# Last expert layer: one 512-column product spreads the combination weights of two units that lie 16 apart

**Profile.** One profiled execution on the slowest core, in us unless ns is written; L12 is line 12 of the kernel. 1 busy time (PEld: TensorE's weight loads), 2 busy tenths in 40 slices (PEclk: granted clock), 3 DMA queues, 4 the chain that ended last, 5 costly groups with the idle time before them and its releaser, 6 DMA issues. The chain is left out here.

```text
span 274.3 us, 4823 instructions; the slowest of 8 cores (272.5 to 274.3 us)
## 1 busy us (share of the span) xinstructions
PE 250.1 (91%) x1665; PEld 188.1 (69%) x1665; DVE 174.9 (64%) x421; ACT 145.2 (53%) x272; POOL 131.6 (48%) x192
## 2 busy tenths in 40 slices
PE   1698889889999899999978999999999999799996
PEld 1544655556557568878755677789989895599894
DVE  1529573685421689999985695878858562481663
ACT  4530353536483474445633856765647556469910
POOL 9632979678941039980062278547866500000000
PEclk9999999999999999999999999999999999999999
DMA  5484131402200042300010800000000000000000
GB/s 129 153 256 102 24 131 42 153 2 79 86 3 0 0 155 76 97 0 1 2 39 20 307 1 0 1 2 0 2 2 2 0 2 0 2 0 2 1 0 19
DMA packets 6055, 13.02 MB, mean 47 GB/s; under 512 B 1808, under 2 KB 3472, under 8 KB 5904
## 3 DMA queue, kind: packets, MB, share of 16 engines
q1 hardware_dynamic: 6032, 12.72, 15.2%
HBM read 12.59 MB, written 0.13 MB: 46 GB/s over the span
## 5 line engine op out<-in xcount | busy, mean ns | idle before, releaser
L614 ACT ACTIVATE cau_pT<-ps 128x512 f32<-128x512 f32 (+1 forms) x48 | 24.4, 528 | 29.7 <-PE ps L508 29.3
L672 DVE TENSOR_REDUCE cau_negmax<-ps 128x2 f32<-128x256 f32 (+3 forms) x32 | 25.6, 821 | 12.2 <-PE ps L484 12.1
L1186 DVE CUSTOM_DVE_ANT_0 ps<-ps,rel_diag 128x512 f32<-128x512 f32 x32 | 22.3, 700 | 15.4 <-PE ps L900 14.0
L1090 ACT ACTIVATE rel_probs<-ps,rel_negmax 128x512 f32<-128x512 f32 x32 | 21.9, 689 | 11.7 <-DVE rel_negmax L1186 11.1
L1095 ACT COPY rel_pT<-ps 128x512 f32<-128x512 f32 x31 | 18.1, 583 | 11.8 <-PE ps L981 11.8
L1480 PE MATMUL ps<-h_hi,up_hi 128*128 128x512 f32 (+1 forms) x68 | 24.0, 353 | 0.0
L1868 POOL TENSOR_TENSOR up_lo<-raw,up_hi 128x512 fp32r<-128x512 f32 (+1 forms) x18 | 23.1, 1283 | 1.4
L1481 PE MATMUL ps<-h_lo,up_hi 128*128 128x512 f32 (+1 forms) x68 | 23.0, 338 | 0.0
L1482 PE MATMUL ps<-h_hi,up_lo 128*128 128x512 f32 (+1 forms) x68 | 23.0, 338 | 0.0
L981 PE MATMUL ps<-const,rel_probs 128*128 128x128 f32 x128 | 19.2, 274 | 0.1
L67 PE MATMUL ps<-idle 128*128 128x256 bf16 x124 | 17.6, 273 | 1.6 <-DVE ln_modulated L342 1.2
(11 more groups left out here) (303 smaller groups left out, 676.1 us busy)
## 6 DMA issues: line engine op xcount, KB each, us to landing
raw<-in_up SPq DMA_DIRECT2D x8, 512.0 KB, 3.8
down<-in_down SPq DMA_DIRECT2D x1, 2176.0 KB, 9.8
wqk<-in_wqk SPq DMA_DIRECT2D x2, 512.0 KB, 5.7
raw<-in_down SPq DMA_DIRECT2D x2, 512.0 KB, 3.5
wmod<-in_wmod SPq DMA_DIRECT2D x2, 384.0 KB, 5.9
const_own<-in_own SPq DMA_DIRECT2D x1, 522.0 KB, 4.1
raw<-in_pe SPq DMA_DIRECT2D x1, 512.0 KB, 3.6
raw<-in_wp SPq DMA_DIRECT2D x1, 512.0 KB, 4.2
```

Of the source, the lines that this page charges most:

```text
L614: act.activation(pT[:, (g * HG + h) % NPT, kind * T:kind * T + w], exp_bank(n)[:, 0:w], ACT.Exp).then_inc(exp_ready, 1)
L672: ve.tensor_reduce(negmax[:, i, col:col + QW + 1:QW], ps[:, first:first + 2, 0:(i + 1) * P], AX_X, ALU.max, negate=True).then_inc(max_read ...
L1090: act.activation(probs[:, n % 2, i, :], S(i), ACT.Exp, bias=negmax[:, n, i:i + 1], scale=-1.0).then_inc(exp_ready, 1)
L1186: ve.tensor_tensor_reduce(S(i), S(i), diag_of(n, i), -1.0, -NEG, ALU.add, ALU.min, negmax[:, n, i:i + 1]).then_inc(max_ready, 1)
```

**Timings so far.**

| what | value |
|---|---|
| time, median of 3 (lowest to highest) | 276.37 us (276.18 to 277.61) |
| span of the profiled execution, slowest core | 274.3 us |
| spans of the 8 cores | 272.5 to 274.3 us, granted clock 1.000 on all |
| PE busy, whole span | 250.1 us (91%) |
| PE busy, 240.0 to 251.2 us | 11.20 of 11.20 us |
| PE busy, 255.3 to 271.7 us | 16.34 of 16.40 us |
| DVE busy, 255.3 to 271.7 us | 9.70 of 16.40 us |
| ACT busy, 255.3 to 271.7 us | 6.15 of 16.40 us |
| `combine` (L1670) | 32 products of 128x256 |
| `select` (L1944) | 8 GpSimd casts, 4.9 us, from 168.9 to 203.6 us |
| PE busy, 188 to 215 us (attention) | 26.93 of 27.00 us |

**Computes.**

```
tidx, tw = _route(xf, router_w, correction_bias)      # 8 of 64 experts per token, weights tw
combine = zeros((T, E)).at[arange(T)[:, None], tidx].add(tw)
def body(acc, ew):
    wu, wd, c = ew
    return (acc + c[:, None] * (relu2(xf @ wu) @ wd), None)
routed, _ = scan(body, zeros_like(xf), (up_w, down_w, combine.T))
shared = relu2(xf @ shared_up_w) @ shared_down_w
return routed + shared                                # relu2(a) = relu(a)**2
```

**Modification.** The 64 experts are cut into two halves of 32. The router's stack now holds high and low parts of one half in 64 rows and those of the other half in the next 64, so the turn takes four transposes to 64 partitions where it took two to 128, and `CT` is 64 x 512 (half, token) instead of 128 x 256. A step's two routed units are now 16 units apart (m-1 and m-1+16) instead of neighbours, so one product of 512 columns with one block of `select` serves both. `select` has 32 experts and 64 rows in use, made by 4 casts. The first router (not grouped) is left as it was.

```diff
     def turn(self, pe):
         pe.wait_ge(self.stacked, 2)
-        for t in range(self.NT):
-            tr = pe.transpose(self.bank[:, t * P:(t + 1) * P], self.stack[:, t, :].bitcast(F32), self.k["ident"])
+        rows = P // self.halves_of_experts
+        for half in range(self.halves_of_experts):
+            for t in range(self.NT):
+                at = (half * self.NT + t) * P
+                tr = pe.transpose(self.bank[0:rows, at:at + P], self.stack[:, t, half * rows:(half + 1) * rows].bitcast(F32), self.k["ident"])
         tr.then_inc(self.turned, 1)
...
-        copy(self.CT[:], self.bank[:, 0:self.NT * P]).then_inc(self.ready, 1)
+        n = self.halves_of_experts
+        copy(self.CT[:], self.bank[0:P // n, 0:n * self.NT * P]).then_inc(self.ready, 1)
...
-        ve.tensor_copy(stack[:, :, 0:E], comb[:]).then_inc(self.stacked, 1)
+        if self.grouped:
+
+            parts = stack[:].rearrange("p t (half s e) -> p t half s e", half=2, s=2)
+            high, low, whole = parts[:, :, :, 0, :], parts[:, :, :, 1, :], comb[:].rearrange("p t (half e) -> p t half e", half=2)
+        else:
+            high, low, whole = stack[:, :, 0:E], stack[:, :, 64:64 + E], comb[:]
+        ve.tensor_copy(high, whole).then_inc(self.stacked, 1)
         ve.wait_ge(self.stacked, 1)
-        ve.tensor_tensor(stack[:, :, 64:64 + E], comb[:], stack[:, :, 0:E].bitcast(F32), ALU.subtract).then_inc(self.stacked, 1)
+        ve.tensor_tensor(low, whole, high.bitcast(F32), ALU.subtract).then_inc(self.stacked, 1)
...
-        CT = sb("CT", [P, TQ], F32R)
+        CT = sb("CT", [P // 2, 2 * TQ], F32R)
...
+        unit = lambda m, q: q if m == 0 else NSH + m - 1 + q * (STEPS - 1)
...
-                    u = 2 * m + q
+                    u = unit(m, q)
...
             def combine(m):
                 wait_past(pe, hidden_ready, m - 2)
-                for q in range(2):
-                    e = 2 * (2 * (m - 1) + q)
-                    mm = pe.matmul(C(m)[:, side(q)], select[:, e:e + 2, :].rearrange("p e i -> p (e i)"), CT[:], start=True, stop=True)
-                mm.then_inc(comb_ready, 1)
+                e = 2 * (m - 1)
+                pe.matmul(C(m), select[0:P // 2, e:e + 2, :].rearrange("p e i -> p (e i)"), CT[:], start=True, stop=True).then_inc(comb_ready, 1)
...
-        select1 = sb("select1", [P, E1, P // 2], F32R)
+        select1 = sb("select1", [P, E1 // 2, P // 2], F32R)
...
-                for e in range(0, E1, 8):
+                for e in range(0, E1 // 2, 8):
                     select_experts(pool, e)
                     yield
```

More of the change, by code:

```diff
@@ L1337, in __init__ @@
         self.stacked, self.turned, self.ready = sem("stacked"), sem("turned"), sem("ready")
+        self.halves_of_experts = 2 if grouped else 1
     def zero(self, pool):
@@ L1724, in _ @@
             router.zero(pool)
-COMMON = (("ident", P), ("causal", P), ("future", P), ("neg_lo_q", 1), ("neg_lo_k", 1), ("one_row", 1), ("experts", E1))
+COMMON = (("ident", P), ("causal", P), ("future", P), ("neg_lo_q", 1), ("neg_lo_k", 1), ("one_row", 1), ("experts", E1 // 2))
 FLAGS = (("early", 1), ("late", 1), ("scale_early", 1), ("scale_late", 1))
@@ L1985, in common_constants @@
         "neg_lo_q": -1.0 * (part == 1), "neg_lo_k": -1.0 * (part == 2) + one_row,
-        "one_row": one_row, "experts": (i % E1 == np.arange(E1)[None, :]),
+        "one_row": one_row, "experts": (i % (E1 // 2) == np.arange(E1 // 2)[None, :]),
     }
```

**Predicted.** TensorE was taken to set the time in the last expert stage. Merged products -0.15 us and added transposes +0.22 us sum to about +0.1 us, forecast as no change: 276.4 us, between 275.8 and 277.1 us.

**Outcome.** New time over old: 1.0204, so slower.

| | before | after |
|---|---|---|
| time, median | 276.96 us (276.18 to 277.61, 4 executions) | 282.88 us (282.17 to 312.94, 4 executions) |
| ratio after / before | | 1.0204, 95% interval 1.0175 to 1.0232 |
| time of the profiled execution | not listed | 282.17 us |
| its span, slowest core | 274.3 us | 280.4 us |
| last expert stage in the chain of waits, from the router's projection to the last addition | 271.68 - 239.37 = 32.31 us | 277.66 - 239.72 = 37.94 us |

The one execution of 312.94 us fell in a slower state of the chip in which the cores of one die run at a lower clock; the ratio leaves it out. The other three take 282.65 us in the mean, against 276.93 us before: the kernel is 5.7 us slower, and 5.6 us of that lie in the last expert stage.

What follows compares the result with a forecast made beforehand.

Steps and rivals of the forecast that it cites:

- TensorE bounds the stage: Last expert stage: the chain of waits stays on TensorE from the router's projection to the last down product, only short gaps.
- Two combination products of 256 columns held TensorE for 0.23 us a step, and the one of 512 columns was to hold it for 0.23 us too: Each step of the last expert stage: one 512-column product replaces two of 256, both 0.23 us; halved rows don't shorten passage.
- The term of the sum: Merged combination product over 16 steps of the last expert stage: at most 0.15 us gained, entered as -0.15 us.
- The saving of 0.01 us per step: Combination product in each step: gain of at most about 0.01 us, allowing for rounding of the profile's rows.
- Two more transposes for up to 0.22 us: Turn of the router's result, same TensorE path: two added transposes cost up to 0.22 us.
- The copy to `CT` without a wait: Before the first `combine`: copy takes about 0.69 us, not 0.43, ending about 252.38 us; load at 252.59 us before, 0.22 later after.
- VectorE's multiplication comes just in time, which might take back half of the gain: Steps of the last expert stage: VectorE's multiplication is only just ready for the next step, so half the gain may go.
- Four casts fewer on GpSimd: In the attention, where TensorE is busy nearly without a break: four casts fewer bring little.
- The rival named for a slower kernel: Steps: single 64-row product holds TensorE 0.39 us, not 0.23; 16 x 0.16 = 2.5 us more, 278.9 us; slower over 0.5%: 0.04.

**Why the prediction was wrong.**

The prediction was no change: 276.4 us, range 275.8 to 277.1 us, with a chance of 0.04 for a kernel slower by over 0.5%. Measured were 282.88 us against 276.96 us, ratio 1.0204.

**The main cause.** The change halves the rows that the combination product works on, from 128 to 64, while every product around it keeps 128. At each change from one row count to the other, so on both sides of the product, the next weight load started only as the product ahead was ending (0.07 us before its end, where it had been 0.26 to 0.38 us), and TensorE lost about 0.19 us. That makes 30 changes, of which 28 are felt. Two kernels with the products of two steps side by side, one on 64 rows with 16 changes and one on 128 rows with none, give 0.196 us for each change; 28 of them would be 5.5 us, and the stage lost 5.4 us. With the product put back on 128 rows, half of them zeros, and all else as changed, the kernel took 1.0014 times the time of before (interval 0.9984 to 1.0045), and a step (this product and four down products) 1.10 us instead of 1.49 us. With the 64 rows kept and the 512-column product cut into two of 256 columns it stayed slow (1.0177), so the width has no part in it. With the 64-row products of two steps side by side, which leaves 16 changes, it took 1.0082, though the order alone is worth about 0.5 us of that gain. That the change of row count costs this time is shown, for 64 rows among 128. That the 0.19 us are the load's own time is read from the like size (183 to 190 ns) and was not tested; what the array does in that time no run shows.

The Trainium skill states, in TensorEngine Tiling (Array Packing), Key Properties, that "Changing tiling mode (not just tile) drains the TensorE". The traces agree if a product with 64 weight rows counts as another mode than one with 128: loads stop for 0.33 us ahead of the 64-row one and for 0.24 us behind it, each until the product ahead is all but out, and between two 64-row products they don't.

**TensorE bounds the stage: right.** It was held throughout the steps, before (16.34 of 16.40 us) and after (19.36 of 19.36 us). That is why the lost time went into the result, but for two of the 30 changes, which fell where TensorE waited for VectorE anyway.

**Two combination products of 256 columns held TensorE for 0.23 us a step, and the one of 512 columns was to hold it for 0.23 us too: here it failed.** The 0.23 us came from a 512-column product of the first expert layer, which has 128 weight rows and stands among products of 128 rows. The prediction asked of the step from 128 to 64 rows only whether it would shorten the passage, and not what it would do to the products beside it. The product itself does hold the engine 0.23 us, as the second of two side by side shows (0.66 us for both). But as it stands in the kernel it takes 0.43 us, and the down products behind it 1.06 instead of 0.87 us. The term of the sum was -0.15 us for all steps and measured about +5.4 us (a stage longer by 5.63 us, less 0.22 us for the transposes). The saving of 0.01 us per step never showed: with 128 rows and one product the step stayed at 1.10 us.

The row that would have told it was in the trace before. In the attention of the last layer the first four heads take their scores with 32 weight rows (L956), between products of 128. The timeline of weight loads there:

```profile
162.21 0.18 PEld L956 LDWEIGHTS ps<-rel_kst,rel_qst 32*128 32x128 f32 x1 [0.34 <-issue]
162.64 0.19 PEld L898 LDWEIGHTS ps<-pe_hi,rel_ghi 128*128 128x128 f32 x1 [0.25 <-issue]
162.75 0.19 PEld L899 LDWEIGHTS ps<-pe_lo,rel_ghi 128*128 128x128 f32 x1
```

A gap of 0.34 us ahead of the load with fewer rows, one of 0.25 us behind it, none behind that: the pattern of the slow kernel (0.33 and 0.24 us). The length of the gap ahead is not always this: over the eight such loads it is 0.17 to 0.76 us, depending on the products ahead. Common to the eight is that the load starts 0.06 to 0.08 us before the product ahead ends, as in the slow kernel.

**Two more transposes for up to 0.22 us: right.** The turn of the router's result took 0.44 instead of 0.22 us, and the kernel with the product back on 128 rows had a stage longer than before by 0.20 us.

**The copy to `CT` without a wait: right.** It took 0.68 us (0.69 was said) and ended 0.63 us ahead of the first load that needs it. The forecast's own numbers gave 0.43 us of room; the rest is that this load, too, started late.

**VectorE's multiplication comes just in time, which might take back half of the gain: not put to the test.** There was no gain to take back, and the longer steps gave VectorE 0.64 us of room.

**Four casts fewer on GpSimd: right.** They brought nothing that can be seen: TensorE was busy 26.93 of 27.00 us in the attention, before and after.

**The rival named for a slower kernel, a single product that holds TensorE for its listed 0.39 us instead of 0.23 us and so 278.9 us: half of the size, and the wrong mechanism.** The product did hold TensorE for 0.43 us. But no product of 512 columns does so by itself: on 128 rows the same one held it for 0.23 us, and so did the second of two 64-row ones side by side. And half of the cost stands where the rival did not look, in the down products.

**What to carry to other kernels.**

On a stage that TensorE holds, count not only columns but how often the number of weight rows changes from one product to the next: each change cost about 0.19 us here, and the two of a step together more (0.39 us) than the two narrow products that were to be merged (0.23 us). Fill up to the row count of the neighbours with zeros, or put the products with few rows next to each other; the zeros cost nothing that the timing shows (ratio 1.0014, interval 0.9984 to 1.0045, with half of the rows empty). The kernel with both, 128 rows and the products of two steps side by side, is the only one that came out below the time of before (ratio 0.9971, interval 0.9951 to 0.9992). And before a duration is taken over from another place, compare the row counts of the product and of its neighbours there. These runs show it for 64 rows among 128, and the trace before has the same pattern for 32 among 128; other row counts were not tried.

**What was not expected of the hardware.**

- The load of 64-row weights takes as long as that of 128 rows: 183 ns against 190 ns. The Trainium skill says the same in TensorE: Matmul & The Clock Gate, LDWEIGHTS (loading the stationary operand), where the time goes by columns and not by rows. What changed is when the load could start, not its length.
- A change in the number of weight columns alone did not act like this. The turn's four transposes have weights of 128 rows x 64 columns; their loads follow the 128-column ones without a gap (251.30 us, 0.44 us for four), and the chain gives 0.44 us for four where it gave 0.22 us for two.
- The cost shows in the wrong rows. The down products rose from 383 to 402 ns in the mean, though neither they nor their inputs changed, and the profile gave VectorE, which was done 0.2 us earlier, as the end of the idle time ahead of the 64-row loads.
